# Shared expert in nine steps of 128 tokens with a contraction of 128 + 64, and the tokens of a pass found by one-hot products inside the loop

## Chip, cores and metric

The kernel runs on one core of a Trainium2 chip. The metric is the device time of one execution in microseconds (us); the time of a kernel is the median of several executions. TensorE is called PE, VectorE DVE, ScalarE ACT, GpSimd POOL, and the engine that issues most transfers SP.

## What is computed

One layer of a vision tower: patches to tokens, layer norm, attention with fake quantization, layer norm, and a mixture of experts. The change touches only the last part. There are 576 tokens of width 192, 128 experts of which each token takes 6 (at most 192 tokens for one expert), an inner width of 464 for a routed expert and of 928 for the shared one. All of it is float32.

```python
h = tok(x)
h = h + attn(layernorm(h))
h = h + ffn(layernorm(h))

def ffn(x):                                   # 576 x 192
    sig = sigmoid(x @ Wg.T)
    idx = top_k(sig + e_bias, 6)
    w = 2.5 * sig[idx] / sum(sig[idx])
    for e in range(128):                      # at most CAP = 192 tokens of each
        xb = x[tokens_of(e)]
        g, u = split(xb @ W_gate_up[e])
        routed[tokens_of(e)] += w_of(e) * ((silu(g) * u) @ W_down[e])
    shared = (silu(x @ Wsg) * (x @ Wsu)) @ Wsd
    return routed + shared
```

## The kernel before

**Up to the experts** (the first 131 us) the kernel does embedding, attention and the second layer norm, which writes z2 in six tiles of 96 tokens. PE turns z2, ACT copies it to z2T (L720), PE makes the router's logits.

**The shared expert** takes 12 steps (L1002): 96 tokens by half of the inner width. A step has four gate and up products (L940, contraction 96 + 96, 464 columns), four transposes of the product of two steps earlier (L950), and four down products (L961). ACT takes gate and up out of PSUM (L738, L748), POOL multiplies them (L514), ACT copies the transposed rows (L744, L745).

**Routing runs beside it on DVE.** After the top 6 of each token DVE counts the tokens of each expert, ranks the experts by count, and writes a table of which expert is worked on in which pass. Then it makes every expert's sorted list of tokens, 8 at a time: 24 rounds of a max (L1408) and 23 of a match and replace (L1410). PE picks the lists by rank at steps 9 and 12, and DVE turns them into row numbers (L1414 to L1455). POOL gathers the rows of the first pass (L536) when these are there.

**Between the two stages** PE turns the first rows (L1029), waits until the last shared rows are copied and a bank of PSUM is zeroed (L1458), and runs the first upper product (L1040). DVE reads four numbers into its registers (L1460, L1461, L1465), adds the residual h to the shared result (L1493), ACT stores that as the start of the sums (L771) and then takes the gate out of PSUM (L764).

**The loop over experts** has 13 passes (12 of the loop and one behind it). A pass works on one expert with up to 192 tokens and one with up to 64: an upper item of 128 rows and a lower one of 64 + 64 rows, the two halves of the lower one on two column halves of PE (L1046, L1047, L1071, L1072). Within a pass PE does: lower gate, transposes of the upper item, lower up, turning of the next rows, upper down (L1064), next upper gate (L1040), transposes of the lower item, next upper up, turning of the next rows, lower down. DVE makes the products (L1478), copies the transposed rows (L1482) and the results (L1486). POOL gathers rows (L536) and adds results to the sums in memory (L541, L546), each behind a copy of the row numbers (L531). SP loads the weights of later passes.

**At the end** SP reads the sums back, DVE adds them, and SP and ACT store the output.

All engines run instruction streams of their own, in the order in which they are written; semaphores join them. `value_load` reads a number from SBUF into a register of the engine, and what stands behind it waits for it.

Of the kernel before, what the change touches and what calls it, by code (L numbers as in the profile page):

```python
# [49 lines left out]
DOWN_FULL = 3  # L50
DOWN_REST = INNER - DOWN_FULL * 128
# [5 lines left out]
ROUNDS, ROUNDS_UPPER = CAP // 8, ROWS // 8  # L57
SUM_ROWS = TOKENS + TT
PASSES_MAX = max(E // 2, KEPT_MAX // (SMALL + 1))
RANKS = PASSES_MAX + 2  # L60


STEPS, LAG = 2 * NT, 2
W_STEP = 4
TABLE_ROUNDS, UPPER_ROUNDS = 4, 20
LISTS_STEP, KEPT_STEP, TABLES_STEP, UPPER_STEP, LOWER_STEP = 1, 3, 4, 9, 12


TABLE = E
RING = 2  # L70
NOWHERE = 65536.0
# [15 lines left out]
C_INDEX = C_HEADV + REP * SEQ  # L87
C_END = C_INDEX + 3


def constants():
# [16 lines left out]
    c[1:128, C_INDEX + 1] = NOWHERE  # L108
    c[REST:128, C_INDEX + 2] = SUM_ROWS
# [10 lines left out]
def vit_tower(nc, patches, conv_w, conv_b, pos_table, w_in, w_out, w_gate, e_bias,  # L120
              w_gate_up, w_down, ws_gate, ws_up, ws_down, consts, out):
# [6 lines left out]
    with ExitStack() as ctx:  # L128
# [8 lines left out]
        ident = cst[:, C_IDENT:C_IDENT + 128]  # L137
        ones = cst[:, C_ONES:C_ONES + 128]
        count = cst[:, C_COUNT:C_COUNT + TABLE]
        ident_b = keep("ident_b", [128, 128], BF16)  # L140
        steps_b = keep("steps_b", [TT, NT + 1, TT], BF16)
        ones_b = keep("ones_b", [128, 128], BF16)
        h = keep("h", [TT, NT, D])
        wg = keep("wg", [HALF, 2, E])
        bias = keep("bias", [TT, E])
        sh_gu = keep("sh_gu", [HALF, 2, 2, WIDE])
        sh_d = keep("sh_d", [128, 2, DOWN_FULL + 1, D])
# [63 lines left out]
        z2 = moe("z2", [TT, NT, D])  # L211
        z2T = moe("z2T", [HALF, 2, TOKENS])
# [7 lines left out]
        order = moe("order", [E, 2, TOKENS])  # L220
        lists = moe("lists", [E, CAP])
# [9 lines left out]
        left = moe("left", [128, 2, 2, RANKS])  # L231
        from_up = moe("from_up", [128, RANKS], I32)
        from_low = moe("from_low", [128, RANKS], I32)
        to_low = moe("to_low", [128, RANKS], I32)
        at = moe("at", [128, 4], I32)
        b_gu = moe("b_gu", [HALF, RING, 2 * WIDE])
        b_d = moe("b_d", [128, RING, (DOWN_FULL + 1) * D])
        s_g = moe("s_g", [HALF, 2, INNER])
        s_u = moe("s_u", [HALF, 2, INNER])
        s_d = moe("s_d", [128, DOWN_FULL + 1, D])  # L240
# [46 lines left out]
        z2_ready, z2T_done, z2T_ready = sem("z2_ready"), sem("z2T_done"), sem("z2T_ready")  # L287
        logits_done, sig_ready = sem("logits_done"), sem("sig_ready")
        mask_ready, lists_done, order_ready, kept_ready, kept_done = sem("mask_ready"), sem("lists_done"), sem("order_ready"), sem("kept_ready"), sem("kept_done")
        wsum_ready, w_ready = sem("wsum_ready"), sem("w_ready")  # L290
        upper_listed, lower_listed, listed_up, listed_low = sem("upper_listed"), sem("lower_listed"), sem("listed_up"), sem("listed_low")
        from_up_ready, from_low_ready = sem("from_up_ready"), sem("from_low_ready")
# [4 lines left out]
        sums_ready, sums_stored = sem("sums_ready"), sem("sums_stored")  # L297
# [12 lines left out]
        yy_done, bank_zeroed = sem("yy_done"), sem("bank_zeroed")  # L310
# [6 lines left out]
        def half_rows(dram, a):  # L317

            rows = TOKENS // 2
            return dram[a * rows:(a + 1) * rows, :].rearrange("(t p) d -> p t d", p=TT)  # L320

        def half_tiles(a):
            return slice(a * NT // 2, (a + 1) * NT // 2)

        def shared_turned(n):

            return (4, innerT[:, :, 0:TT]) if n == STEPS - 1 else (2, sh_iT[:, :, :])
# [19 lines left out]
        def _(sp):  # L347
# [8 lines left out]
            for i in range(2):  # L356
                part = slice(i * INNER, (i + 1) * INNER)
                sp.dma_start(sh_gu[:, i, :, 0:INNER], ws_gate[:, part].rearrange("(c p) n -> p c n", p=HALF)).then_inc(ld_shared, 16)
                sp.dma_start(sh_gu[:, i, :, INNER:WIDE], ws_up[:, part].rearrange("(c p) n -> p c n", p=HALF)).then_inc(ld_shared, 16)
                full = ws_down[i * INNER:i * INNER + DOWN_FULL * 128, :]  # L360
                sp.dma_start(sh_d[:, i, 0:DOWN_FULL, :], full.rearrange("(c p) n -> p c n", p=128)).then_inc(ld_shared, 16)
                sp.dma_start(sh_d[0:DOWN_REST, i, DOWN_FULL, :], ws_down[i * INNER + DOWN_FULL * 128:(i + 1) * INNER, :]).then_inc(ld_shared, 16)

            sp.wait_ge(z2_ready, NT)
            sp.dma_start(z_rows[0:TOKENS, 0:D].rearrange("(t p) d -> p t d", p=TT), z2[:, :, :]).then_inc(z_stored, 16)
# [15 lines left out]
            def load_big_d(e, slot):  # L381

                sp.dma_start(b_d[:, bass.ds(slot, 1), 0:DOWN_FULL * D].rearrange("p a (c n) -> p (a c) n", n=D),
                             w_down[bass.ds(e, 1), 0:DOWN_FULL * 128, :].rearrange("a (c p) n -> p (a c) n", p=128)).then_inc(big_d_loaded, 16)
                sp.dma_start(b_d[0:DOWN_REST, bass.ds(slot, 1), DOWN_FULL * D:(DOWN_FULL + 1) * D].rearrange("p a n -> p (a n)"),
                             w_down[bass.ds(e, 1), DOWN_FULL * 128:INNER, :].rearrange("a p n -> p (a n)")).then_inc(big_d_loaded, 16)
# [6 lines left out]
            def load_small_d(e):  # L393

                sp.dma_start(s_d[:, 0:DOWN_FULL, :], w_down[bass.ds(e, 1), 0:DOWN_FULL * 128, :].rearrange("a (c p) n -> p (a c) n", p=128)).then_inc(small_d_loaded, 16)
                sp.dma_start(s_d[0:DOWN_REST, DOWN_FULL, :], w_down[bass.ds(e, 1), DOWN_FULL * 128:INNER, :].rearrange("a p n -> p (a n)")).then_inc(small_d_loaded, 16)
# [9 lines left out]
            sp.wait_ge(big_d_loaded, 32)  # L406
            load_big_d(second, 1)

            with sp.Fori(0, more) as i:
# [18 lines left out]
                sp.wait_ge(big_d_loaded, 32 * (i + 2))  # L428
# [5 lines left out]
            for a in range(2):  # L434
                sp.dma_start(last[:, 0, half_tiles(a), :], half_rows(sums_up, a)).then_inc(last_loaded[a][0], 16)
            sp.wait_ge(lower_added, 16 * passes + 16)
            sp.nop()
            for a in range(2):
                for j in (1, 2):
                    sp.dma_start(last[:, j, half_tiles(a), :], half_rows(sums_low[(j - 1) * SUM_ROWS:(j - 1) * SUM_ROWS + TOKENS, :], a)).then_inc(last_loaded[a][j], 16)  # L440
            sp.wait_ge(last_added, 1)
            sp.dma_start(half_rows(out, 0), last[:, 0, half_tiles(0), :]).then_inc(stored[0], 16)
# [4 lines left out]
            sp.wait_ge(big_d_loaded, 32 * passes + 32)  # L447
            sp.sem_inc(all_landed, 1)
            for a in range(2):
                sp.wait_ge(stored[a], 16)  # L450
# [3 lines left out]
        def _(pool):  # L454
# [48 lines left out]
            for rows, added in ((sums_up, upper_added), (sums_low, lower_added)):  # L503
# [12 lines left out]
            for n in range(STEPS):  # L516
                shared_product(n)
                if n == 0:
                    pool.memset(xt[:], 0.0).then_inc(xt_zeroed, 1)
# [96 lines left out]
        def _(act):  # L616
# [110 lines left out]
            for n in range(STEPS + LAG):  # L727
# [5 lines left out]
                if n < STEPS:  # L733
                    act.wait_ge(sh_gu_done, 2 * n + 1)
                    if m >= 0:

                        act.wait_ge(sh_in_ready, m + 1)
# [854 lines left out]
```

## Time and profile before

| | us |
|---|---|
| median of 3 runs | 358.85 (357.49 to 360.09) |
| the profiled execution, its own time | 356.4 |
| its span | 354.4 |
| PE busy | 278.6 (79%) |
| DVE busy | 180.1 (51%) |
| POOL busy | 126.8 (36%) |
| ACT busy | 99.8 (28%) |

The span is what the trace shows; the execution took 2.0 us more. Busy shares are means over stages with different limits, so the prediction reads the trace stage by stage.

### The profile page before, as it was taken

The numbers are of one execution on the slowest core, as the hardware profiler recorded it, in microseconds if no ns is written. First come the engines' busy times: TensorE is split into PE (matmuls) and PEld (weight loads), VectorE is DVE, ScalarE is ACT, GpSimd is POOL, SyncE is SP. The second block draws the span as 40 slices with busy tenths as digits, with TensorE's granted clock in tenths as the row PEclk, the third lists the DMA queues.
The fourth block names the chain that finished last, engine by engine and source line by source line (L and its number), as shares of the span: only waits on it lengthen the run. The fifth ranks groups of instructions, "written<-read, shape, count | busy, mean of one in ns | idle before, by whom it ended". The sixth has DMA issues, their size and how long they took to land.

```text
span 354.4 us, 5362 instructions
## 1 busy us (share of the span) xinstructions
PE 278.6 (79%) x1499; PEld 168.3 (47%) x1503; DVE 180.1 (51%) x466; ACT 99.8 (28%) x207; POOL 126.8 (36%) x157
## 2 busy tenths in 40 slices
PE   4998930126376599999999899999999999999910
PEld 2775520124254164656656265555655554665510
DVE  0076599546458947599993233333343333333403
ACT  0053479242443154323332112111211111111100
POOL 8000000813000403252214346556556555555530
PEclk9899955555569699999999789999999999999965
DMA  7960000000000340019201468999999999888644
GB/s 258 257 139 1 0 0 1 2 0 0 0 2 1 93 132 2 0 44 287 69 0 36 127 150 217 253 220 265 223 236 235 236 230 247 229 222 222 157 101 105
DMA packets 34652, 44.29 MB, mean 125 GB/s; under 512 B 4259, under 2 KB 29890, under 8 KB 34638
## 3 DMA queue, kind: packets, MB, share of 16 engines
q1 hardware_dynamic: 27776, 36.38, 37.8%
q0 software_dynamic: 5680, 6.83, 10.0%
q10 hardware_dynamic: 1182, 0.91, 0.9%
q8 instruction: 7, 0.11, 0.1%
q14 instruction: 7, 0.06, 0.1%
HBM read 40.56 MB, written 5.73 MB: 131 GB/s over the span
## 4 chain that ended last, share of the span: by engine, by line
PE 63%; DVE 15%; issue 6%; DMA 6%; ACT 4%; POOL 3%; SPq 1%; DVEq 1%; ACTq 0%; POOLq 0%
PE ps L1046 12%; PE ps L940 11%; PE ps L1040 11%; PE ps L1071 5%; PE ps L1064 5%; PE ps L961 4%; DMA wi<-in_w_in 4%; PE ps L1053 3%; PE ps L847 2%; PE ps L807 2%; PE ps L1029 2%; DMA last<-sums_low 1%; DVE row L1265 1%; DVE row L1271 1%; DMA sums_low<-yrow,at 1%
## 5 line engine op out<-in xcount | busy, mean ns | idle before, releaser
L1046 PE MATMUL ps<-b_gu,xT 96*64 x104 | 47.2, 577 | 1.7 <-ACT xT L760 1.7
L1040 PE MATMUL ps<-b_gu,xT 96*128 (+1 forms) x104 | 44.6, 552 | 0.0
L940 PE MATMUL ps<-sh_gu,z2T 96*96 96x464 f32 x96 | 41.0, 554 | 0.0
L1482 DVE COPY innerT<-ps 128x512 f32<-128x512 f32 x26 | 18.0, 691 | 43.7 <-PE ps L1054 43.7
L536 POOL DMA_INDIRECT xt<-z_rows,at x28 | 29.8, 1065 | 20.8 <-POOL at L531 20.8
L764 ACT ACTIVATE silu_g<-ps 128x464 f32<-128x464 f32 x26 | 14.5, 557 | 68.9 <-PE ps L1047 34.1
L470 POOL PARTITION_ALL_REDUCE gm<-am x10 | 4.6, 464 | 78.8 <-DVE am L1361 13.8
L1478 DVE SCALAR_TENSOR_TENSOR inner<-ps,cur,silu_g 128x464 f32<-128x464 f32 x26 | 18.2, 701 | 26.4 <-PE ps L1047 14.9
L514 POOL TENSOR_TENSOR sh_i<-sh_g,sh_u 96x464 f32<-96x464 f32 x12 | 14.0, 1167 | 49.0 <-ACT sh_u L748 49.0
L541 POOL DMA_INDIRECT sums_up<-yrow,at x13 | 21.0, 1613 | 11.0 <-POOL at L531 11.0
L546 POOL DMA_INDIRECT sums_low<-yrow,at x13 | 20.9, 1605 | 11.2 <-POOL at L531 10.1
L807 PE MATMUL ps<-idle 128*128 128x512 bf16 x60 | 18.0, 456 | 8.6 <-DVEq L1364 6.7
L1047 PE MATMUL ps<-s_u,xT 96*64 96x464 f32 x52 | 24.6, 598 | 0.0
L1040 PEld LDWEIGHTS ps<-b_gu,xT 96*128 96x128 f32 x104 | 18.4, 189 | 11.0 <-issue 10.8
L760 ACT ACTIVATE xT<-ps 96x256 f32<-96x256 f32 x26 | 9.9, 380 | 47.3 <-PE ps L1029 47.2
L1047 PE MATMUL ps<-s_g,xT 96*64 96x464 f32 x52 | 22.7, 557 | 0.0
L1046 PEld LDWEIGHTS ps<-b_gu,xT 96*64 96x64 f32 x104 | 13.3, 139 | 18.5 <-issue 18.0
L1486 DVE COPY yrow<-ps 128x192 f32<-128x192 f32 x26 | 9.3, 357 | 23.2 <-PE ps L1064 12.3
L940 PEld LDWEIGHTS ps<-sh_gu,z2T 96*96 96x96 f32 x96 | 14.5, 163 | 12.5 <-issue 12.2
L1071 PE MATMUL ps<-b_d,innerT 128*64 (+1 forms) x104 | 19.7, 332 | 0.8 <-DVE innerT L1482 0.8
L1064 PE MATMUL ps<-b_d,innerT 128*128 (+1 forms) x104 | 19.9, 336 | 0.0
L1072 PE MATMUL ps<-s_d,innerT 128*64 128x192 f32 (+1 forms) x104 | 19.7, 332 | 0.0
(245 smaller groups left out, 528.3 us busy)
## 6 DMA issues: line engine op xcount, KB each, us to landing
b_gu<-in_w_gate_up SPq DMA_DIRECT2D x14, 696.0 KB, 7.4
s_g<-in_w_gate_up SPq DMA_DIRECT2D x13, 348.0 KB, 4.2
s_u<-in_w_gate_up SPq DMA_DIRECT2D x13, 348.0 KB, 5.2
b_d<-in_w_down SPq DMA_DIRECT2D x14, 288.0 KB, 3.4
s_d<-in_w_down SPq DMA_DIRECT2D x13, 288.0 KB
xp<-in_patches SPq DMA_DIRECT2D x6, 288.0 KB, 9.7
sums_low<-zrow POOLq DMA_DIRECT2D x1, 1008.0 KB
last<-sums_low SPq DMA_DIRECT2D x4, 216.0 KB, 3.8
```

What stands on the lines that cost most here:

```text
L536: pool.indirect_dma_start(xt[:, j, :], None, z_rows[:, :], bass.IndirectOffsetOnAxis(at[:, j:j + 1], 0), bounds_check=last_x, oob_is_err=F ...
L541: pool.indirect_dma_start(sums_up[:, :], bass.IndirectOffsetOnAxis(at[:, 2:3], 0), yrow[:, 0, :], None, bounds_check=last_up, oob_is_err=F ...
L546: pool.indirect_dma_start(sums_low[:, :], bass.IndirectOffsetOnAxis(at[:, 3:4], 0), yrow[:, 1, :], None, bounds_check=last_low, oob_is_err ...
L807: pe.matmul(ps[:, bank, :], idle[:, 0:128], idle[:, :], start=True, stop=True)
L940: mm = pe.matmul(ps[0:TT, up, 0:INNER], z2T[:, kc, t * TT:(t + 1) * TT], sh_gu[:, half, kc, up * INNER:(up + 1) * INNER], start=(kc == 0), ...
L1040: mm = pe.matmul(ps[:, up, 0:INNER], xT[:, kc, :], big_half(slot, up, kc), start=(kc == 0), stop=(kc == 1))
L1046: pe.matmul(ps[0:REST, up, 0:INNER], xT[:, kc, 0:REST], big_half(slot, up, kc), start=(kc == 0), stop=(kc == 1))
L1047: mm = pe.matmul(ps[REST:ROWS, up, 0:INNER], xT[:, kc, REST:ROWS], (s_g, s_u)[up][:, kc, :], start=(kc == 0), stop=(kc == 1))
L1064: mm = pe.matmul(ps[:, 3, 0:D], innerT[0:rows, c, :], big_down(slot, c, rows), start=(c == 0), stop=(c == DOWN_FULL))
L1071: pe.matmul(ps[0:REST, 3, 0:D], innerT[0:rows, c, 0:REST], big_down(slot, c, rows), start=(c == 0), stop=(c == DOWN_FULL))
L1072: mm = pe.matmul(ps[REST:ROWS, 3, 0:D], innerT[0:rows, c, REST:ROWS], s_d[0:rows, c, :], start=(c == 0), stop=(c == DOWN_FULL))
L1478: dve.scalar_tensor_tensor(inner[:], ps[:, 1, 0:INNER], cur[:, j:j + 1], silu_g[:], ALU.mult, ALU.mult).then_inc(inner_ready[j], 1)
```

## The change

**Shared expert.** It takes nine steps: eight of 128 tokens by half of the inner width, and a ninth with the last 64 tokens and both halves at once on two column halves. The contraction of 192 is split into 128 and 64 instead of 96 and 96. The 64 rows of the gate and those of the up product stand on the two row halves of PE (z2T has them twice, rows 0 to 63 and 64 to 127), and their two products follow one another. For this ACT copies the last 64 columns of z2 behind each row (L730), ahead of the copies to z2T. ACT copies transposed rows in one piece (116 x 512). The transposes and down products of steps 7 and 8 stand between the first products of the loop's first pass.

**Finding tokens.** The 24 rounds are gone. PE sums how many earlier tokens have an expert (`ranks`), DVE makes from it each token's place in each expert's list (`place`). For one pass, DVE compares the column of the pass's expert with 0 to 191 and 0 to 63 (`hot_of_big`, `hot_of_small`), PE multiplies this one-hot matrix with the token numbers (`ids`, 12 products with 3 columns), and DVE makes row numbers (`found_rows`, `list_rows`). The first three passes are found at steps 4 to 6 of the shared expert, each later one in the loop, three passes ahead. DVE's top of the loop has four value loads where it had two.

**Sums.** SP stores h as the start of the sums right after the layer norm; the shared result stays in SBUF and is added at the end. The zeroed bank and the addition ahead of the loop are gone. The down weights lie in 4 parts of 116 rows instead of 3 of 128 and one of 80, and take one transfer instead of two. At the end each sum is read back in three transfers instead of two.

```diff
-STEPS, LAG = 2 * NT, 2
+SHARED_TILES, SHARED_REST = TOKENS // ROWS, TOKENS % ROWS
+STEPS, LAG = 2 * SHARED_TILES + 1, 2
...
+            for half in range(2):
+                some = slice(3 * half, 3 * half + 3)
+                act.wait_ge(z2_ready, 3 * half + 3)
+                act.activation(z2[:, some, D:D + LOWER_D], z2[:, some, UPPER_D:D], ACT.Copy).then_inc(z2_twice, 1)
...
-                for kc in range(2):
-                    mm = pe.matmul(ps[0:TT, up, 0:INNER], z2T[:, kc, t * TT:(t + 1) * TT],
-                                   sh_gu[:, half, kc, up * INNER:(up + 1) * INNER], start=(kc == 0), stop=(kc == 1))
+                    pe.matmul(ps[:, 0, 0:INNER], z2T[:, 0, tokens], sh_gu[:, half, 0, :], start=True, stop=False)
+                    if n >= 1:
+                        pe.wait_ge(sh_u_ready, n)
+                    pe.matmul(ps[:, 1, 0:INNER], z2T[:, 0, tokens], sh_gu[:, half, 1, :], start=True, stop=False)
+                    pe.matmul(ps[:, 0, 0:INNER], z2T[0:LOWER_D, 1, tokens], sh_gu[0:LOWER_D, half, 2, :], start=False, stop=True)
+                    mm = pe.matmul(ps[:, 1, 0:INNER], z2T[LOWER_D:128, 1, tokens], sh_gu[LOWER_D:128, half, 2, :], start=False, stop=True)
...
+            def ids():
+                for item in range(2):
+                    for t in range(NT):
+                        mm = pe.matmul(ps[:, 6, 4 * item:4 * item + 3], one_hot[:, t, item * ROWS:(item + 1) * ROWS], ids_b[:, t, :], start=(t == 0), stop=(t == NT - 1))
+                mm.then_inc(ids_done, 1)
...
             pe.wait_ge(x_loaded[0], 16)
             turn_x(0)
-            pe.wait_ge(sh_y_ready, NT)
-            pe.wait_ge(bank_zeroed, 1)
-            keep_busy(BUSY_ITEMS)
+            shared_down(STEPS - 2)
+            shared_turn(STEPS - 1)
...
+                pe.wait_ge(one_hot_ready, i + 4)
+                pe.wait_ge(listed, i + 3)
+                pe.sem_inc(pe_passed, 1)
+                ids()
                 down_of_lower(slot, now)
...
-            def list_round(k):
-                link(dve.max(lists[:, some], order[:, k % 2, :]))
-                    link(dve.match_replace(order[:, (k + 1) % 2, :], lists[:, some], order[:, k % 2, :], 0.0))
+            def hot_of_big(big):
+                dve.tensor_tensor(one_hot[:, :, 0:CAP], place[:, :, bass.ds(big, 1)].to_broadcast([TT, NT, CAP]),
+                                  slot_b[:, :].unsqueeze(1).to_broadcast([TT, NT, CAP]), ALU.is_equal)
+            def found_rows():
+                dve.tensor_reduce(found[:, :], ps[:, 6, 0:8].rearrange("p (a b) -> p a b", a=2)[:, :, 0:3], AX.X, ALU.add).then_inc(found_ready, 1)
...
-            dve.wait_ge(sh_y_ready, NT)
-            dve.tensor_tensor(sh_y[:], sh_y[:], h[:], ALU.add).then_inc(sums_ready, 1)
...
+                dve.wait_ge(ids_done, i + 3)
+                hot_of_big(big_ahead)
+                hot_of_small(small_ahead)
+
                 dve.wait_ge(iT_done[1], now)
                 turned_inner(1)
```

PE, one step of the shared expert (the fourth and fifth of before), as it stood:

```order
L940 MATMUL ps<-sh_gu,z2T 96x464 x2
L950 MATMUL ps<-cst,sh_i 128x96 x3
L950 MATMUL ps<-cst,sh_i 80x96
L940 MATMUL ps<-sh_gu,z2T 96x464 x2
L961 MATMUL ps<-sh_d,sh_iT 96x192 x4
```

The same place in the changed kernel (step 4), with the products that find the tokens of the first pass behind it:

```order
L960 MATMUL ps<-sh_gu,z2T 128x464
L963 MATMUL ps<-sh_gu,z2T 128x464
L964 MATMUL ps<-sh_gu,z2T 128x464
L965 MATMUL ps<-sh_gu,z2T 128x464
L985 MATMUL ps<-cst,sh_i 116x128 x4
L996 MATMUL ps<-sh_d,sh_iT 128x192 x4
L1033 MATMUL ps<-ids_b,one_hot 128x3 x12
```

The transposes moved from between gate and up to behind both, and the 12 small products are new; they also stand in every pass of the loop, between the turning of the next rows and the lower down products.

DVE, the body of the loop before, from its top to the result of the upper item and the transposed rows of the lower one:

```order
L1465 TENSOR_LOAD tab
L1465 ISA x3
L1465 TENSOR_LOAD tab
L1465 ISA x2
L1482 COPY innerT<-ps 128x512
L1478 SCALAR_TENSOR_TENSOR inner<-ps,cur,silu_g 128x464
L1515 ISA
L1469 ISA
L1469 COPY cur<-xt 128x1
L1517 REGISTER_ALU
L1518 ISA
L1486 COPY yrow<-ps 128x192
```

DVE in the changed kernel, from the result of the upper item to the end of the body (at its top stand four TENSOR_LOAD rows of L1462):

```order
L1519 COPY yrow<-ps 128x192
L1466 ISA
L1466 TENSOR_TENSOR one_hot<-place,slot_b 96x6x192
L1471 ISA
L1471 TENSOR_TENSOR one_hot<-place,slot_b 96x6x64
L1515 COPY innerT<-ps 116x512
L1511 SCALAR_TENSOR_TENSOR inner<-ps,cur,silu_g 128x464
L1506 ISA
...
L1476 TENSOR_REDUCE found<-ps 128x2
L1481 ISA
L1481 TENSOR_SCALAR rows_at<-found,cst 128x2
L1482 ISA
```

The two comparisons stand between the result of the upper item and the copy of the lower item's transposed rows; the reduction and the row numbers stand behind the lower item's weights and ahead of its result.

## Rows read from the trace of the kernel before

**Rows 1.** Busy us of each engine by stage: PE, PEld, DVE, ACT, POOL, clock, DMA share, GB/s.
```profile
152.00:173.00 21.00, 21.00 (x90) 12.75 (x89) 20.14 (x41) 7.03 (x19) 8.20 (x7) 1.00 0.61 169
191.20:197.50 6.30, 4.32 (x14) 2.13 (x15) 2.18 (x4) 1.52 (x4) 3.19 (x3) 1.00 0.17 48
197.50:211.50 14.00, 13.96 (x60) 7.58 (x62) 3.87 (x11) 1.88 (x4) 4.44 (x7) 0.76 0.67 165
211.50:329.70 118.20, 118.20 (x666) 66.57 (x664) 41.38 (x99) 20.63 (x44) 67.34 (x89) 1.00 0.92 232
```
**Rows 2.** The chain that ended last, in time (start, us, what): shared expert.
```profile
131.66 6.23 PE ps L940 x16
...
161.61 1.30 PE ps L961 x8
162.91 1.56 PE ps L940 x4
...
166.36 1.30 PE ps L961 x8
...
188.11 1.30 PE ps L961 x8
```
**Rows 3.** The same chain between the stages; DVEq is DVE's sequencer.
```profile
193.19 0.31 DVEq L1465
...
193.81 0.30 DVEq L1465
...
194.65 1.33 DVE sh_y L1493
...
197.54 0.60 PE ps L1046
```
**Rows 4.** Timeline of one pass (start, us, engine, line): what sets its parts.
```profile
238.74 0.36 DVE L1486 COPY yrow<-ps 128x192 f32<-128x192 f32 x1 [0.88 <-PE ps L1064]
239.20 1.07 POOL L536 DMA_INDIRECT xt<-z_rows,at  x1 [0.82 <-POOL at L531]
240.74 0.69 DVE L1482 COPY innerT<-ps 128x512 f32<-128x512 f32 x1 [1.64 <-PE ps L1054]
241.32 1.61 POOL L541 DMA_INDIRECT sums_up<-yrow,at  x1 [0.85 <-POOL at L531]
...
242.41 0.38 PE L1071 MATMUL ps<-b_d,innerT 128*64 x1
...
243.77 0.55 PE L1046 MATMUL ps<-b_gu,xT 96*64 x1
243.77 0.55 PE L1047 MATMUL ps<-s_g,xT 96*64 96x464 f32 x1
...
245.42 0.55 PE L1053 MATMUL ps<-cst,inner 128*128 128x128 f32 x3
...
246.12 0.69 DVE L1482 COPY innerT<-ps 128x512 f32<-128x512 f32 x1 [1.78 <-PE ps L1054]
```
**Rows 5.** Timeline: six weight loads of 96x128 bf16, for products of one column.
```profile
138.19 0.24 PEld L975 LDWEIGHTS ps<-ones_b,mask 96*128 96x128 bf16 x6
```
**Rows 6.** Timeline: DVE on two SBUF tensors, and a POOL copy beside one.
```profile
43.59 1.96 DVE L1247 TENSOR_TENSOR k_blk<-k_q,headk_b 96x3456 bf16<-96x3456 bf16 x1
...
194.63 1.34 DVE L1493 TENSOR_TENSOR sh_y<-sh_y,h 96x1152 f32<-96x1152 f32 x1
...
194.88 1.14 POOL L531 COPY at<-from_up 128x1 int32<-128x1 int32 x1 [2.39 <-DVE cur L1469]
```
**Rows 7.** Timeline of ACT ahead of the shared expert, and a copy of 96 x 192.
```profile
127.44 1.30 ACT L720 ACTIVATE z2T<-ps 96x288 f32<-96x288 f32 x4 [2.66 <-PE ps L831]
...
133.39 0.55 ACT L738 ACTIVATE sh_g<-ps 96x464 f32<-96x464 f32 x1
134.81 0.55 ACT L748 ACTIVATE sh_u<-ps 96x464 f32<-96x464 f32 x1 [0.87 <-PE ps L940]
135.52 1.17 POOL L514 TENSOR_TENSOR sh_i<-sh_g,sh_u 96x464 f32<-96x464 f32 x1 [14.26 <-ACT sh_u L748]
```

More of the change, by code:

```diff
@@ L446, in _ @@
             sp.wait_ge(big_gu_loaded, 16 * passes + 16)
-            sp.wait_ge(big_d_loaded, 32 * passes + 32)
+            sp.wait_ge(big_d_loaded, 16 * passes + 16)
             sp.sem_inc(all_landed, 1)
-            for a in range(2):
-                sp.wait_ge(stored[a], 16)
+            sp.wait_ge(stored[0], 16)
+            sp.wait_ge(stored[1], 32)
         @block.gpsimd
@@ L575, in _ @@
                 landed_x = pool.snap(16 * soon)
-                for j, place in ((0, from_up), (1, from_low)):
+                for j in range(2):
+                    pool.wait_ge(listed, after)
                     pool.wait_ge(x_loaded[j], landed_x)
@@ L582, in _ @@
                     pool.sem_inc(pool_passed, 1)
-                    take(j, place, soon, after)
+                    take(j, soon, after)
                     pool.sem_inc(pool_passed, 1)
@@ L588, in _ @@
                         pool.sem_inc(pool_passed, 1)
-                        take(2, from_up, i, now)
+                        take(2, i, now)
                         pool.wait_ge(y_ready[0], now)
@@ L595, in _ @@
                         pool.sem_inc(pool_passed, 1)
-                        take(3, to_low, i, now)
+                        take(3, i, now)
                         pool.wait_ge(y_ready[1], soon)
@@ L602, in _ @@
             pool.sem_inc(pool_passed, 1)
-            take(2, from_up, more, passes)
+            take(2, more, passes)
             pool.wait_ge(lower_added, 16 * passes)
             pool.sem_inc(pool_passed, 1)
-            take(3, to_low, more, passes)
+            take(3, more, passes)
             pool.wait_ge(y_ready[0], passes)
@@ new lines, in _ @@
+            dve.wait_ge(tables_ready, 1)
+            dve.wait_ge(place_ready, 2)
+            for k in range(AHEAD):
+                if k:
+                    dve.wait_ge(ids_done, k)
+                hot_of_big(expert(k))
+                hot_of_small(expert(RANKS + k))
+                dve.wait_ge(ids_done, k + 1)
+                found_rows()
+                dve.wait_ge(found_ready, k + 1)
+                list_rows(k)
+            dve.memset(sh_y[0:ROWS - SHARED_REST, SHARED_TILES, :], 0.0).then_inc(rest_zeroed, 1)
@@ L1570, in halves, with upper_lower, shared_gate_up @@
         return np.ascontiguousarray(np.asarray(w).T.reshape(2, HALF, -1).transpose(1, 0, 2))
+    def upper_lower(w):
+        both = np.zeros((128, 2, w.shape[1]), np.float32)
+        both[:, 0, :], both[0:LOWER_D, 1, :] = w[0:UPPER_D], w[UPPER_D:D]
+        return both
+    def shared_gate_up(gate, up):
+        gate, up = (w.reshape(D, 2, 1, INNER) for w in (gate, up))
+        lower = np.concatenate([gate[UPPER_D:D], up[UPPER_D:D]], axis=0)
+        return np.concatenate([gate[0:UPPER_D], up[0:UPPER_D], lower], axis=2)
     x = np.asarray(x).reshape(IMAGES, CHANNELS, GRID, PATCH, GRID, PATCH).transpose(1, 3, 5, 0, 2, 4)
```

473 lines of the change are left out of this document (239 added, 234 removed).

## Prediction, made before the changed kernel had run

> **What bounds the kernel now.** I read the busy times by stage first, then the chain that ended last, then the timeline of one pass. In the shared expert PE is busy without a gap (21.00 of 21.00 us), at the full clock of 2.4 GHz [rows 1]. DVE is at 20.14 of 21.00 there, with the lists, but PE doesn't wait for it. In the loop PE is busy in all of 118.20 us: 11 passes of 10.75 us. So both stages are bound by PE, and only what PE does less, or waits less, counts there. Between them lies a stretch that PE doesn't bound: from 188.11, the start of the last but one group of down products [rows 2], to 197.54, the first lower product of the loop [rows 3]. DVE's four value loads (about 0.6 us each: 193.19 to 193.81) and its addition of 1.33 us stand on the chain there. The first pass then takes 14.00 us at a mean granted clock of 0.76, against 10.75 at 1.00 in every later one: 3.25 us are lost to the clock, behind the stretch in which PE was busy for only 4.32 of 6.30 us [rows 1].
>
> **The change, part by part.** I follow PE from 131.66, the start of the shared expert [rows 2].
>
> *Ahead of it.* ACT copies z2's last columns twice. The second copy stands ahead of four copies that take 1.30 us together, 0.33 each, and are on the path [rows 7]. I take 0.33 and a handover: 0.45 us. Start 132.1. Bounds: 0.1 (hidden behind PE's transposes) to 0.8 (both seen).
>
> *A full step.* Before, one took 166.36 - 161.61 = 4.75 us: two pairs of gate and up products of 1.56, four down products of 1.30 [rows 2], and 0.33 that is left for four transposes of 96 columns. A gate or up product takes 0.78 whatever its number of tokens is, for its 464 columns stream. After: two products of full contraction, 1.56; the two of 64 rows side by side, 0.78; transposes of 128 columns, 0.33 x 128/96 = 0.44; down 1.30. With 0.07 for changing the split of the array this is 4.15. No row shows two row halves at work. The nearest shows two column halves: L1046 and L1047 both start at 243.77 and both last 0.55 [rows 4], so I take the lower bound, 0.78 for the pair; the upper is 1.56.
>
> The Trainium skill (TensorEngine Tiling (Array Packing), Key Properties) says that changing the tiling mode drains TensorE. The trace prices such a change, full array after column halves, at little: from the last of four lower products (243.77 + 4 x 0.39 = 245.33) to the transposes at 245.42 pass 0.09 us [rows 4].
>
> *The start.* Step 0 ends at 134.5. PE then waits for ACT's gate copy (0.55), since gate and up now end together: 0.75. Step 1 with its transposes, which wait for the up copy and for POOL (0.55, 1.17) [rows 7], ends at 138.1. The 27 small products of `ranks` stand for 18 before. Six of that kind take 0.24, so 0.04 each [rows 5], 0.053 with 128 columns: 1.5 us at most. That is 139.6. The masks are there, as before, so nothing new waits.
>
> *Steps 2 to 8.* 7 x 4.15 = 29.05, 0.4 for the two small table products, and three times `ids`. One `ids` is 12 weight loads of 96 x 128 with 3 columns: 12 x 0.04 = 0.48 by rows 5. Together 170.6. DVE is not late: without the lists it has 20.14 of 21 us free [rows 1], and a round of comparing and listing (1.9 + 0.8 + two value loads of 0.6) fits a step of 4.15 + 0.5. The rows of the first pass are gathered from about step 5 on and have 10 us to land.
>
> *The junction.* No wait of PE on a zeroed bank or on the addition is left, and the work beside it covers ACT's copies: 0.3 for value loads, turning 0.3, down of step 7 1.3, transposes 0.45, upper products 3.1, turning 0.3, down of step 8 2.6 (eight products one after the other). 170.6 + 8.35 = 178.95. The loop begins at about 179.0 instead of 197.54: 18.5 us less.
>
> *The clock.* PE is now never idle for more than about 0.75 us ahead of the loop, so I expect the full clock in the first pass: 3.25 less. In the rows it came behind the stretch with PE at 4.32 of 6.30 us [rows 1].
>
> *The loop.* `ids` adds 0.48 to PE in each of 12 passes; nothing hides it, as PE is full. DVE's two extra value loads add 1.2 at the top. There the copy of the transposed rows waited for PE and began at 246.12, 2.35 us into the pass; with 1.2 more it begins at 3.55 at worst and ends at 4.24, and PE wants it at about 4.2 (its lower up products and the turning end then): 0 to 0.1. The comparisons cover 1152 and 384 elements. DVE took 1.34 for 1152 in float32 and 1.96 for 3456 in bfloat16 [rows 6], so 0.9 to 1.9. They stand where DVE was idle for 1.64 ahead of the copy of the lower item's transposed rows (240.74), which PE needs only at 242.41, and 0.48 later now [rows 4]. Even at 1.9 they are covered; with no cover they would cost 12 x 1.9 = 23 us. The reduction and the row numbers (about 0.8) stand beside the lower down products of 1.3. I take 0.12 for all waits: 0.6 a pass, 7.2 us for 12.
>
> *The rest.* Transposes, down products and down weights keep their columns and bytes, with two DMA issues of SP less in a pass. The last pass has no `ids`. The reading back has two more issues of SP on the path and one addition less: between -1 and +1, taken as 0. h is stored early, beside idle DMA.
>
> **Sum.** 18.5 + 3.25 - 7.2 = 14.55 off the span of 354.4: 339.9, and 341.9 for the profiled execution's 356.4. The median stands 2.45 above that execution, so I forecast 358.85 - 14.55 = 344.3.
>
> **Rivals.**
> 1. *The row halves don't run side by side.* For it: no row shows it. Against it: the column halves do. Nine steps become 0.78 longer, 7.0 us: 351.3. Chance 0.10.
> 2. *The clock falls all the same*, in the first pass or at the thin start of the shared expert, where PE waits and then has small products only. 3.25 more: 347.6. Chance 0.12.
> 3. *DVE is late in the loop*, by value loads that don't begin before its last copy ends, or since part of the comparisons meets POOL. 0.6 more a pass: 351.5. Chance 0.14.
> 4. *DVE and POOL exclude each other, and the loop is bound by them* (the side of slower). The comparisons read two SBUF tensors. When DVE added two such tensors at 194.63, POOL's copy beside it took 1.14 us, until DVE had ended [rows 6]. In a pass the comparisons begin when POOL gathers (239.20, 1.07) and adds (241.32, 1.61) [rows 4]. If each waits for the other, the big comparison ends at 239.2 + 1.07 + 1.34 = 241.6, the small one behind the adding, which then is 1.6 long, at 243.8, and the copy of the transposed rows at 244.5. PE wants it at 242.9: 1.6 us, and a pass costs 0.6 + 1.6 = 2.2 more. 12 x 2.2 = 26.4 against the 21.75 won: 363.5. It decides from 1.8 us a pass on. Against it: the gather itself may not need the port, only the copy of 0.2 ahead of it. Chance 0.06.
>    The Trainium skill (SBUF — State Buffer, Terms) says that DVE and GpSimd hold a shared port pair for a full instruction and that the loser blocks. The trace agrees for the copy; whether an indirect DMA counts, no row shows.
> 5. *Two of 1 to 3 together:* 355 to 359. Chance 0.08. *Better than 340* (the pass grows by less than 0.4, no wait at the start): 0.02.
>
> My forecast holds with 0.48. A change of 1% is about what a measurement of this kernel can tell from none. Cases 1 to 3, the forecast and the better case are faster by over 1%: 0.86. Case 5 is within 1%: 0.08. Case 4 is slower: 0.06. The range of 340 to 353 takes in the forecast and cases 1 to 3 and leaves out 0.16; its low end is the forecast with `ids` at 0.3 us, its high end case 1 or 3 with the read-back 1 us longer.
>
> **What the profile after would show.** The loop starts at 179 (row halves serial: 186). L964 and L965 start together. The clock is 1.00 between 132 and the end of the loop. A pass is 11.35 us; if it is 12 or more, the copy of transposed rows or the comparisons will stand ahead of PE's idle time, and POOL's DMA_INDIRECT rows will be longer than 1.07 and 1.61. I am wrong if PE waits in the shared expert for one-hot matrices or row numbers, or if the loop grows by more than 1.8 us a pass.

## The result, and the profile after

| | before | after |
|---|---|---|
| median (lowest to highest), us | 358.17 (356.79 to 360.09) | 399.13 (397.16 to 400.45) |
| ratio, 95% interval | | 1.117 [1.111, 1.122] |
| span of the profiled execution | 354.4 | 398.4 |

The changed kernel is slower by 11.7%. The forecast was 344.3, with 340 to 353 as its range. Some executions are over 1.5% slower than the fastest of their kernel; the ratios leave these out, the medians do not.

First the slices of the page of the changed kernel: busy tenths in 40 slices of 10 us each, TensorE's clock, the DMA engines' share, and GB/s.

```profile
PE   4999610344938899999967995995994996898740
PEclk9998955555597999999995995797698699599585
DMA  7830000000003304633583865847658478377325
GB/s 247 246 102 2 0 1 0 2 0 0 2 0 112 90 0 119 174 110 93 126 203 98 192 163 138 198 115 171 162 121 194 121 166 191 108 169 170 105 67 156
```

From 200 us on PE has dents, the clock falls in the same slices or the next ones, and DMA swings between 98 and 203 GB/s. The busy times by stage of the changed kernel (columns as in [rows 1]) put figures on it:

```profile
134.50:170.00 35.50, 34.84 (x205) 20.29 (x203) 18.29 (x76) 13.28 (x26) 14.66 (x15) 1.00 0.34 87
170.00:182.00 12.00, 12.00 (x67) 7.76 (x68) 0.90 (x3) 4.07 (x9) 3.67 (x6) 1.00 0.27 80
182.00:187.00 5.00, 4.92 (x27) 2.12 (x25) 0.77 (x2) 0.92 (x3) 0.57 (x1) 1.00 0.36 99
200.00:371.00 171.00, 139.40 (x762) 75.79 (x760) 64.31 (x151) 19.68 (x42) 73.84 (x87) 0.84 0.66 157
```

Up to 187 the kernel runs in the way that was forecast: PE all but full, the clock at 1.00, the wait between the stages gone. The loop is what [rows 1] do not show: PE busy for 139.40 of 171 us, 0.84 for the clock, and 157 GB/s where there were 232. By the timeline of PE, the first lower products of the loop's first pass, and those of the pass behind the loop, stand at

```profile
181.91 0.60 PE L1075 MATMUL ps<-b_gu,xT 96*64 x1
...
371.19 1.03 PE L1075 MATMUL ps<-b_gu,xT 96*64 x1 [3.85 <-DMA s_g<-in_w_gate_up]
```

so 12 passes took 189.28 us, 15.77 each, against (329.69 - 197.54) / 12 = 11.01 before. The group of these products, and what PE waited for in it, with the one-hot products of DVE below:

```profile
L1075 PE MATMUL ps<-b_gu,xT 96*64 x104 | 64.6, 758 | 31.8 <-DMA s_g<-in_w_gate_up 31.8
L1466 DVE TENSOR_TENSOR one_hot<-place,slot_b 96x1152 bf16<-96x1152 bf16 x15 | 20.4, 1357 | 1.7 <-issue 1.7
L1471 DVE TENSOR_TENSOR one_hot<-place,slot_b 96x384 bf16<-96x384 bf16 x15 | 8.2, 547 | 0.0
```

In nine waits PE stood 31.8 us for the small item's gate weights. The same products took 758 ns in the mean where they take 559 in the first experiment below: part of them ran at the lower clock of 1.2 GHz, as the 0.84 of the loop says. The page's issues tell that the gate weights land in 11.4 us now; the page of before has 4.2 for the same 348 KB.

```profile
s_g<-in_w_gate_up SPq DMA_DIRECT2D x13, 348.0 KB, 11.4
s_u<-in_w_gate_up SPq DMA_DIRECT2D x13, 348.0 KB, 9.1
```

The timeline of SP's queue over one and a half passes (start, us that the issue held the queue) shows what stands ahead of them:

```profile
238.75 0.30 SPq L398 DMA_DIRECT2D s_d<-in_w_down  x1
241.93 3.46 SPq L388 DMA_DIRECT2D b_d<-in_w_down  x1
247.47 3.34 SPq L393 DMA_DIRECT2D s_g<-in_w_gate_up  x1
251.64 0.32 SPq L393 DMA_DIRECT2D s_u<-in_w_gate_up  x1
252.36 0.33 SPq L383 DMA_DIRECT2D b_gu<-in_w_gate_up  x1
260.30 0.30 SPq L398 DMA_DIRECT2D s_d<-in_w_down  x1
260.82 0.41 SPq L388 DMA_DIRECT2D b_d<-in_w_down  x1
263.31 3.24 SPq L393 DMA_DIRECT2D s_g<-in_w_gate_up  x1
```

Most issues take 0.3 to 0.4 us. Three hold the queue for over 3 us, and each stands behind transfers of down weights (116 partitions): b_d at 241.93 behind s_d, s_g at 247.47 and 263.31 behind b_d. Not every issue behind one is held: b_d at 260.82 took 0.41. The loads of a pass move the bytes that they moved before. What differs is the down weights' shape: 116 partitions.

**Theory 1** is made of that. The Trainium skill (DMA: Bandwidth & Descriptors, Why a DMA increments its semaphore by 16 and not by 1) says that a transfer is spread over the largest number of engines up to 16 that divides the outer dimension of both sides: 16 for 128 or 80 partitions, but 4 for 116 = 4 x 29, and from SP's queue always the lowest-numbered ones. By it, those four move 87 KB of a pass's gate and up weights (1392 / 16) and 696 / 4 = 174 KB of down weights, 261 KB, where each engine had 130. **Theory 2:** the one-hot products and POOL's work hold each other up, and the DMA is late as a consequence. **Theory 3:** the products with 3 columns break PE's rhythm, and the clock does the rest.

### The profile page after: what moved, and what is told of

Read it like the earlier page. It is cut to its first block, busy times and chain, and to the rows that moved or that the text cites. A ratio compares the mean times of both kernels' runs of the same rounds, so it can differ in the third digit from the quotient of the medians.

```text
span 398.4 us, 5712 instructions
## 1 busy us (share of the span) xinstructions
PE 295.3 (74%) x1639; PEld 173.3 (43%) x1639; DVE 174.9 (44%) x462; ACT 94.5 (24%) x186; POOL 130.8 (33%) x154
## 4 chain that ended last, share of the span: by engine, by line
PE 48%; DMA 22%; DVE 12%; issue 7%; SPq 5%; ACT 3%; POOL 2%; POOLq 0%; DVEq 0%
DMA s_g<-in_w_gate_up 18%; PE ps L1075 10%; PE ps L1069 5%; PE ps L830 4%; PE ps L1092 3%; PE ps L996 3%; PE ps L1082 2%; PE ps L860 2%; PE ps L1098 2%; PE ps L964 2%; SPq L388 2%; PE ps L960 2%; DMA xp<-in_patches 2%; SPq L379 2%; PE ps L963 2%
## 5 line engine op out<-in xcount | busy, mean ns | idle before, releaser
L1075 PE MATMUL ps<-b_gu,xT 96*64 x104 | 64.6, 758 | 31.8 <-DMA s_g<-in_w_gate_up 31.8
L1515 DVE COPY innerT<-ps 116x512 f32<-116x512 f32 x26 | 17.8, 686 | 76.6 <-PE ps L1082 62.5
L528 POOL COPY at<-rows_at 128x1 int32 (+1 forms) x54 | 15.4, 286 | 75.6 <-DVE cur L1502 61.2
L1511 DVE SCALAR_TENSOR_TENSOR inner<-ps,cur,silu_g 128x464 f32<-128x464 f32 x26 | 18.2, 701 | 38.9 <-PE ps L1069 21.0
L1076 PE MATMUL ps<-s_g,xT 96*64 96x464 f32 x52 | 32.3, 759 | 0.0
L1092 PE MATMUL ps<-b_d,innerT 116*128 x104 | 23.6, 379 | 0.2 <-issue 0.2
L1069 PEld LDWEIGHTS ps<-b_gu,xT 96*128 96x128 f32 x104 | 18.5, 191 | 10.8 <-issue 10.8
L521 POOL TENSOR_TENSOR sh_i<-sh_g,sh_u 128x464 f32<-128x464 f32 x9 | 10.5, 1172 | 35.5 <-ACT sh_u L747 25.2
L1092 PEld LDWEIGHTS ps<-b_d,innerT 116*128 116x128 f32 x104 | 20.8, 231 | 2.4 <-issue 2.4
L1082 PEld LDWEIGHTS ps<-cst,inner 128*116 128x116 f32 x104 | 13.4, 152 | 19.3 <-issue 19.2
L1466 DVE TENSOR_TENSOR one_hot<-place,slot_b 96x1152 bf16<-96x1152 bf16 x15 | 20.4, 1357 | 1.7 <-issue 1.7
L1098 PE MATMUL ps<-b_d,innerT 116*64 x104 | 19.7, 332 | 0.8 <-DVE innerT L1515 0.8
## 6 DMA issues: line engine op xcount, KB each, us to landing
s_g<-in_w_gate_up SPq DMA_DIRECT2D x13, 348.0 KB, 11.4
```

Source lines behind the costliest of these rows:

```text
L1069: mm = pe.matmul(ps[:, up, 0:INNER], xT[:, kc, :], big_half(slot, up, kc), start=(kc == 0), stop=(kc == 1))
L1075: pe.matmul(ps[0:REST, up, 0:INNER], xT[:, kc, 0:REST], big_half(slot, up, kc), start=(kc == 0), stop=(kc == 1))
L1076: mm = pe.matmul(ps[REST:ROWS, up, 0:INNER], xT[:, kc, REST:ROWS], (s_g, s_u)[up][:, kc, :], start=(kc == 0), stop=(kc == 1))
L1082: mm = pe.transpose(ps[0:DOWN_ROWS, 2, c * ROWS:(c + 1) * ROWS], inner[:, c * DOWN_ROWS:(c + 1) * DOWN_ROWS], ident)
L1092: mm = pe.matmul(ps[:, 3, 0:D], innerT[:, c, :], big_down(slot, c), start=(c == 0), stop=(c == DOWN_PARTS - 1))
L1098: pe.matmul(ps[0:REST, 3, 0:D], innerT[:, c, 0:REST], big_down(slot, c), start=(c == 0), stop=(c == DOWN_PARTS - 1))
```

## The experiments

Of each kernel that changes the DMA alone, this table gives the mean of the 12 passes, from the starts of the first lower products in its timeline as above. The KB on the busiest DMA engine are of weights alone, an estimate by that rule of the Trainium skill.

| kernel | KB on the busiest engine | us a pass | us, median |
|---|---|---|---|
| before | 130 | 11.01 | 358.2 |
| 10: after, a quarter of the down bytes | 130 | 11.26 | 341.7 |
| 1: after, 112 + 4 | 135 | 11.26 | 343.0 |
| 3: after, 104 + 12 | 141 | 11.26 | 341.7 |
| 7: after, b_d 116, s_d 112 + 4 | 198 | 12.71 | 365.4 |
| 2: before, 116 + 12 | 229 | 13.48 | 393.5 |
| after | 261 | 15.77 | 399.1 |
| 11: after, 116 from ScalarE's queue | 261 | 15.08 | 392.2 |
| 4: after, 58 + 58 | 435 | 22.41 | 482.6 |

The traces bear out how many engines a load gets. They record the increments that each load's semaphore receives: 16 for gate weights of 96 partitions (208 for 13 loads), 5 for a transfer of 116 (65 for the 13 of s_d, 70 for the 14 of b_d), 3 for one of 58 (78 for 26), 21 for a pair of 112 + 4 (273 for 13) and 27 for a pair of 104 + 12 (351 for 13). Those are the engines by that rule, 16, 4, 2, 16 + 4 and 13 + 12, and one increment more for each transfer that gets fewer than 16 engines. A transfer of 116 from ScalarE's queue (run 11) has 5 as well. That the few engines are the same ones for all loads is not in the traces; the sums of the table take it from that rule of the Trainium skill.

**1. The down loads in two transfers, 112 + 4.**

```diff
+DOWN_CUTS = ((0, 112), (112, DOWN_ROWS))
...
-                sp.dma_start(s_d[:, :, :], w_down[bass.ds(e, 1)].rearrange("a (c p) n -> p (a c) n", p=DOWN_ROWS)).then_inc(small_d_loaded, 16)
+                for a, b in DOWN_CUTS:
+                    sp.dma_start(s_d[a:b, :, :], w_down[bass.ds(e, 1)].rearrange("a (c p) n -> p (a c) n", p=DOWN_ROWS)[a:b]).then_inc(small_d_loaded, 16)
```

(b_d and the shared expert's down weights likewise; waits count 32.)

> The changed kernel with each load of down weights (routed and shared) as two transfers, of 112 and of 4 partitions, in place of one of 116. Bytes, layout and everything on the engines stay. Theory 1, the 116-partition transfers are slow: a pass falls from about 16 us to 11.2 us (an undisturbed pass of the changed kernel), the waits for s_g and SP's long issues go away, TensorE is busy without a gap in the loop at clock 1.00, and with the loop's start at 182 the kernel takes 343 to 350 us. The Trainium skill, DMA: Bandwidth & Descriptors, in its section on why a DMA increments its semaphore by 16, says that a transfer goes to as many engines, 16 at most, as divide its outer dimension: 4 for 116 partitions, 16 for 112. Theory 2, the one-hot products of VectorE and GpSimd's work get in each other's way in the loop: nothing of that changes, 395 to 403 us. Theory 3, the third product of the pass (the ids) breaks TensorE's rhythm, the clock falls and all else is a consequence: 395 to 403 us too.

342.97 us (340.32 to 344.02), ratio to before 0.961 [0.955, 0.966]. One transfer cut in two takes some 56 us off the changed kernel. Its slices, its stretch of the loop, and three of its groups:

```profile
PE   3998941032639288999999999999999999999910
PEclk9999895555556969999999999999999999999985
DMA  7940000000000043009902799999999988988535
```
```profile
200.00:319.00 119.00, 119.00 (x774) 69.17 (x772) 64.48 (x151) 20.05 (x43) 68.17 (x86) 1.00 0.95 225
```
```profile
L1079 PE MATMUL ps<-b_gu,xT 96*64 x104 | 45.5, 559 | 0.0
L537 POOL DMA_INDIRECT xt<-z_rows,at x28 | 32.3, 1153 | 21.0 <-POOL at L532 21.0
L1470 DVE TENSOR_TENSOR one_hot<-place,slot_b 96x1152 bf16<-96x1152 bf16 x15 | 20.8, 1385 | 1.7 <-issue 1.7
```

PE is full for 119 us at 1.00 and 225 GB/s, and the one-hot products take what they took (1385 ns, 1357 in the changed kernel). Theories 2 and 3 would have had this kernel at 395 to 403: both fall. With this kernel as the measure, the 171 us from 200 on in the changed one split up: they are 171 / 15.77 = 10.84 passes, which need 10.84 x 11.18 = 121.2 us of a full PE. 31.6 us were idle, and by this estimate the other 139.4 - 121.2 = 18.2 were lost to the lower clock.

**2. The kernel before, with 116.** The 128-partition part of its down loads in two, 116 + 12:

```diff
+                for a, b in ((0, 116), (116, 128)):
+                    sp.dma_start(s_d[a:b, 0:DOWN_FULL, :], w_down[bass.ds(e, 1), 0:DOWN_FULL * 128, :].rearrange("a (c p) n -> p (a c) n", p=128)[a:b]).then_inc(small_d_loaded, 16)
```

> The kernel before, with its 128-partition transfer of the down weights (three blocks) cut in two, 116 and 12 partitions, for both experts of a pass; the 80-partition rest as it is. Bytes and layout stay. Theory 1: 116 partitions load four of the sixteen DMA engines with 2 x 261 / 4 = 130 KB of a pass besides their share of 87 KB of the gate and up weights and some 12 KB of the rest, 229 KB against 261 KB in the changed kernel, whose pass takes 16 us: 14 us a pass in place of 10.75, the kernel 395 to 415 us, TensorE waiting for gate weights with SP's issues at microseconds. Theories 2 and 3, which need the ids in the loop: 356 to 362 us.

393.47 us (389.83 to 396.95), ratio 1.108 [1.100, 1.116]; passes of 13.48 us where 14 were expected, and a median just under the 395 to 415 expected. The loss appears in a kernel without one-hot products or `ids`, so the rest of the change isn't needed for it. PE's stretch in its loop:

```profile
212.00:363.00 151.00, 134.37 (x679) 72.00 (x677) 42.66 (x103) 21.03 (x45) 69.74 (x92) 0.91 0.72 180
```

**8. Its control,** the kernel before with the same cut at 112 + 16.

> The kernel before with its 128-partition down transfers cut at 112 + 16 in place of 116 + 12: one transfer more for each expert as in the run at 116, and each part's rows a multiple of 16. Theory 1 (which rows, not how many transfers): 355 to 359 us. If the further transfers and SP's issues cost: near the 393 us of the run at 116.

358.05 us, ratio 1.005 [1.000, 1.010]. A third transfer for each expert costs nothing that matters; how the rows are cut does.

**3 and 4. Other cuts of the changed kernel:** `DOWN_CUTS` at 104 and at 58.

> The changed kernel with the down loads cut at 104 + 12 partitions. Theory 1 by the rule (8 engines for 104, 12 for 12): 87 + 78 + 6 = 171 KB of a pass on the busiest engines, by 261 KB in 16 us that is 10.5 us, about the 11.2 us that TensorE's work takes: 345 to 360 us. If instead any transfer short of 128 partitions or any second transfer costs: 370 us and more. Theories 2 and 3: 395 to 403 us.

341.65 us (two executions), under the 345 to 360 expected; the loop's passes are as in run 1. The expectation miscounted the engines: the largest divisor of 104 up to 16 is 13 and not 8, and the 27 increments above are those of 13 + 12. So the busiest engines have 87 + 624 / 13 + 72 / 12 = 141 KB and not 171, hardly more than the 135 of run 1. The run shows that a transfer need not have a multiple of 16 rows. What loads between 141 and 198 KB cost was not tried.

> The changed kernel with the down loads cut at 58 + 58 partitions. Theory 1 by the rule (2 engines for 58 = 2 x 29): 696 / 2 + 87 = 435 KB of a pass on two engines, by 261 KB in 16 us that is 27 us a pass, and the kernel 520 to 590 us. If it is the number of rows of one transfer that matters and not its divisors, two transfers of 58 are no worse than one of 116: at most 403 us. Theories 2 and 3: 395 to 403 us.

482.57 us. Two transfers of 58 are far worse than one of 116, as theory 1 says alone; but the pass took 22.41 us, not 27. My rate was too low: 435 KB in 22.41 us are 19.4 KB per us, against 16.5 in the changed kernel. That the changed kernel has stretches in which those engines have nothing queued would explain it, but is not shown. SP's queue in this kernel, start and us held (x2 is the pair of transfers):

```profile
304.25 9.06 SPq L402 DMA_DIRECT2D s_d<-in_w_down  x2
313.59 8.17 SPq L391 DMA_DIRECT2D b_d<-in_w_down  x2
324.00 1.96 SPq L396 DMA_DIRECT2D s_g<-in_w_gate_up  x1
```

17 of a pass's 22 us are issues of down weights that wait.

**7. Only s_d and the shared weights split, b_d as one transfer of 116.**

> The changed kernel with the loads of the small item's and the shared expert's down weights split 112 + 4, those of the big item (b_d) as one transfer of 116 partitions. If the four engines' bytes of a pass set it (87 of gate and up + 87 of b_d + some 6 of s_d = 180 KB, by 261 KB in 16 us 11.0 us, just what TensorE's pass of 11.2 us hides), nearly all comes back: 342 to 352 us. If each 116-partition transfer costs something of its own, half comes back: 366 to 376 us.

365.38 us (two executions, 361.26 and 369.49, 2% apart); the pass of 12.71 is of the first. Neither figure was met: it lies between them. The expectation's sum had an error of mine: 112 partitions over 16 engines are 336 / 16 = 21 KB, so the busiest engines have 87 + 87 + 21 + 3 = 198 KB and not 180. At the changed kernel's 16.5 KB per us that is 12.0 us, near 12.71. The group of the gate products has 13.6 us of waiting left, where the changed kernel had 31.8:

```profile
L1078 PE MATMUL ps<-b_gu,xT 96*64 x104 | 48.1, 586 | 13.6 <-DMA s_g<-in_w_gate_up 13.6
```

**10. 116 partitions, a quarter of the bytes.**

```diff
+                sp.dma_start(dst, w_down[bass.ds(e, 1), 0:DOWN_ROWS, :].rearrange("a p n -> p (a n)")).then_inc(done, 16)
```

> The changed kernel with its 116-partition transfers, which in the loop move only the first of the four blocks (rows 0 to 115 of the 464) of each expert's down weights, 87 KB in place of 348; the other three blocks are left out, and stay those of the first two passes. If the bytes on four engines set it: 87 + 2 x 87 / 4 = 130 KB of a pass on them, as little as with 112 + 4, so 341 to 346 us. If a transfer of 116 partitions costs by its form or by its issue, whatever it moves: near 399 us.

341.65 us (two executions), a pass of 11.26. The transfers still get 5 increments each (65 for 13, 70 for 14), so they still go to 4 engines. A 116-partition transfer costs nothing by its form here; it costs by the bytes that it puts on few engines.

**11. The same transfers from ScalarE's queue.**

```diff
+                act.wait_ge(yy_done, 2 * (i + 1))
+                act.dma_start(s_d[:, :, :], w_down[bass.ds(small, 1)].rearrange("a (c p) n -> p (a c) n", p=DOWN_ROWS)).then_inc(small_d_loaded, 16)
+                act.wait_ge(big_d_loaded, 16 * (i + 2))
+                act.dma_start(b_d[:, bass.ds(i % RING, 1), :].rearrange("p a (c n) -> p (a c) n", n=D),
+                              w_down[bass.ds(big, 1)].rearrange("a (c p) n -> p (a c) n", p=DOWN_ROWS)).then_inc(big_d_loaded, 16)
```

> The changed kernel with the 116-partition transfers of the down weights in the loop issued by ScalarE in place of SyncE, at the same point (behind the pass's last down product); nothing is left out. If the four engines' bytes are the limit, the pass stays between 261 KB / 19 KB per us (the rate of the run at 58 + 58) = 13.7 us and the 16 of the changed kernel: 373 to 399 us. If SyncE's queue is the limit, since its long issues of down weights hold up the gate weights behind them, the pass falls to TensorE's 11.2: 341 to 350 us.

392.20 us (two executions), a pass of 15.08, inside what theory 1 gave. SP's queue is free of the down weights here, none of its issues in the loop takes over 1 us, and yet only 0.7 of the 4.5 us a pass comes back; the wait has moved. Its waits' longest row:

```profile
ACT silu_g L762 <- DMA b_d<-in_w_down: 96.4, 11, 14.6
```

ACT now stands ahead of its gate function until the previous b_d has landed, up to 14.6 us. As this wait is itself new on ACT, like two value loads ahead of it, the run shows that another queue doesn't help as written, not how far a queue without any such wait would get; that was not tried.

**5. The price of finding rows in the loop:** run 1's kernel without one-hot products, `ids`, found and listed rows.

> The split kernel (112 + 4) without the finding of rows in the loop: no one-hot products, no ids on TensorE, no found and listed rows; GpSimd takes the rows of pass 1 for every later pass, so the rows of passes from the third on are not found and the output is another. It prices the work that the change put into the loop. If only TensorE's 12 small products of a pass count, a pass falls from 11.18 to 10.75 us (what it is in the kernel before), 12 passes give 5 us, the kernel 337 to 339 us. If the one-hot products hold up VectorE or GpSimd on the path, it is more: 333 us or less. If they are free altogether, 343.

337.63 us; passes of 10.73 in place of 11.18 us. The finding costs PE's 0.45 us a pass and nothing besides: 12 x 0.45 = 5.4, and the medians of this run and run 1 are 5.3 us apart.

**6. Both 64-row products on one row half,** in run 1's kernel.

```diff
-                    mm = pe.matmul(ps[:, 1, 0:INNER], z2T[LOWER_D:128, 1, tokens], sh_gu[LOWER_D:128, half, 2, :], start=False, stop=True)
+                    mm = pe.matmul(ps[:, 1, 0:INNER], z2T[0:LOWER_D, 1, tokens], sh_gu[0:LOWER_D, half, 2, :], start=False, stop=True)
```

> The split kernel (112 + 4) with both 64-row products of a full step of the shared expert on rows 0 to 63 of the array (the product with the right half of the up weights is left out, the left half's weights are used in its place). If the two halves run at the same time in the split kernel, as their starts in the trace say, the pair goes from 0.97 to 2 x 0.78 us, 8 full steps give 4.7 us: 346 to 349 us. If they only start together and share the array's time, nothing changes: 343.

348.08 us, ratio 0.976 [0.971, 0.981]. The pair in run 1 (first fence, timeline) and here (second fence, chain):

```profile
147.61 0.65 PE L968 MATMUL ps<-sh_gu,z2T 64*128 64x464 f32 x1
147.62 0.65 PE L969 MATMUL ps<-sh_gu,z2T 64*128 64x464 f32 x1
148.11 0.55 PE L968 MATMUL ps<-sh_gu,z2T 64*128 64x464 f32 x1
148.11 0.55 PE L969 MATMUL ps<-sh_gu,z2T 64*128 64x464 f32 x1
```
```profile
148.89 0.97 PE ps L968 x2
149.86 0.78 PE ps L969 x2
```

Side by side 0.97 us, one after the other 1.75. From the shared expert's start to the loop's it is 54.3 us here and 48.2 in run 1: 6.1 for the eight full steps, or 0.77 each. The row halves do run at the same time.

**9. A gap ahead of the loop,** in run 1's kernel.

```diff
+            for k in range(8):
+                act.activation(late_by[:, :], sh_gu[:, 0, 0, :], ACT.Copy).then_inc(act_late, 1)
+                act.wait_ge(act_late, k + 1)
             turned_rows(1)
```

> The split kernel (112 + 4) with eight further copies of 464 columns on ScalarE ahead of its copy of the second turned rows, right before the loop; nothing is left out. TensorE ends its down products at 182.3 us and then has to wait for that copy, about 2.7 us (8 x 0.6 + 0.4 behind 179.7). If the low clock of the first pass before the change came from the idle time of TensorE ahead of it, the granted clock falls in the first pass here too, to 1.2 GHz for some us: the gap of 2.7 and up to 3.25 more, 347 to 349 us. If the clock has nothing to do with the gap: 2.7 more and the clock at 1.00, 345.7 us.

346.82 us, 3.85 more than run 1. Of its two forecasts the one with the clock (347 to 349) was too high by 0.2 and the other (345.7) too low by 1.1; but its executions lie between 343.97 and 349.27, so the trace has to decide. The stages around the gap, columns as in [rows 1]:

```profile
182.00:186.00 4.00, 1.54 (x8) 0.50 (x8) 0.00 (x0) 2.38 (x5) 0.00 (x0) 1.00 0.13 37
186.00:190.00 4.00, 4.00 (x14) 1.36 (x12) 0.69 (x1) 0.56 (x1) 0.00 (x0) 0.57 0.36 89
190.00:194.00 4.00, 4.00 (x21) 2.90 (x20) 2.91 (x6) 0.94 (x2) 1.87 (x2) 1.00 0.67 170
```

PE is idle for 2.96 us ahead of 184.46. The granted clock is still 1.00 up to 186, 0.57 in the mean of the next 4 us, which is mostly the level of 1.2 GHz, and 1.00 again from 190. From the shared expert's start to the loop's last pass it is 187.67 us here and 183.33 in run 1: 4.34 more, of which 1.4 are not the gap. So the clock does follow the idle time, but this gap costs 1.4 us by it, less than the 3.25 of the junction before.

## Why the prediction was wrong

**The step that failed** is in "The rest": "Transposes, down products and down weights keep their columns and bytes, with two DMA issues of SP less in a pass". The bytes do stay. But it counted bytes and issues, not how a transfer's shape spreads the bytes over the DMA engines: with 116 partitions the DMA, not PE, set the loop. It cost 398.4 - 341.1 = 57 us of span (runs 1, 2, 4 and 10 against the changed kernel). The sum put that term at nothing without a price. None of the five rivals was about the DMA. The sign for a pass of 12 us or more named the copy of the transposed rows or the comparisons as what PE would wait for; what stands there is the load of s_g, for 31.8 us. A row could have raised the question: the DMA share was 0.92 in the loop already [rows 1], though the share alone does not decide, as run 1 has 0.95 and loses nothing. The rule of the Trainium skill named above (DMA: Bandwidth & Descriptors) gives twice the bytes on the busiest engines, 261 KB against 130. The pace of before, 130 KB in a pass of 10.75 us or 12.1 KB per us, is a lower bound, and at it 261 KB need 21.6 us. So anything up to a doubled pass was open, and "slower" should have been a rival with a chance of its own.

**Point by point, on run 1's kernel,** which has all of the change but the single transfer. Its span is 341.1, where the sum said 339.9; its median of 342.97 is 0.961 of before, and the forecast 344.3 is 0.959 of before.

- *Ahead.* The shared expert starts at 133.5 to 133.8 in both profiles and not at 132.1. I can't lay this on the copies of z2: the ten profiled kernels that have them start it between 131.3 and 134.8, and the three that don't between 131.5 and 135.4. What the copies cost is below what one profile shows.
- *Row halves:* right in kind (run 6), 0.97 instead of 0.78 us for the pair. The four transposes take 0.58 instead of 0.44. With both a full step takes 4.43 us instead of 4.15, by the chain of the changed kernel:

```profile
145.04 1.30 PE ps L996 x8
146.35 0.78 PE ps L960 x2
147.13 0.78 PE ps L963 x2
147.91 0.58 PE ps L964
148.50 0.38 PE ps L964
148.88 0.58 PE ps L985 x4
149.47 1.30 PE ps L996 x8
```

- *The start of the loop:* 181.9 and 181.7 instead of 179.0. From the shared expert's start, 48.2 us against the 46.9 that I had; before it was 66.0. So 17.9 us were won there; the forecast's 18.5 was net of 0.45 ahead of the start, or 19.0 on this stretch.
- *The clock:* at 1.00 in the first pass, as forecast. That pass still takes 12.1 us and not 11.2, since the last down products of the shared expert reach into it (181.69 to 182.5 in run 1). 14.00 - 12.11 = 1.9 us were won, or 2.3 without the `ids` that the sum counts apart, not 3.25. The clock was right, and what the first pass gains by it was set too high by 0.9.
- *The loop:* a pass of 11.18 to 11.22 instead of 11.35, since `ids` takes 0.45 (run 5) and no wait comes with it. The one-hot products took 1.36 us, inside my 0.9 to 1.9, and were covered. "Whether an indirect DMA counts", which rival 4 left open, run 1's trace answers in the main: of 12 gathers that lie beside a one-hot product for over 1 us, ten take 1.06 or 1.07 us as they do alone, and two take 2.20 and 2.25.
- *The end,* taken as 0: from the last pass's start to the span's end it is 24.2 us in run 1 and 24.7 before.
- *Rivals:* 1 (row halves one after the other) is ruled out by run 6, 3 and 4 (DVE late, DVE and POOL) by run 5. Rival 2, the clock, did not come ahead of the loop's waits: it stood at 1.00 up to 200 us; run 9 shows that a gap would have brought it.

**The better kernel.** Runs 1 and 3 beat both: 342.97 us, 3.9% less than before and 14% less than the change as made. For a use of it, run 1's cut is the plain one.

## What to carry to other kernels

When the partition count of a tile that is loaded from memory changes, work out how many DMA engines the transfer gets before calling its bytes unchanged; a multiple of 16 with a small rest in a second transfer lost nothing here (run 1), nor did the further issue (run 8). Price the bytes on the busiest engine against what the bounding engine has to do in the same pass. And a wait of PE can cost more than its own length, as products behind it run at the lower clock: here 31.6 us idle and some 18 us slow.

## What the runs showed of the hardware

- Loads of 116 partitions in place of 112 + 4, same bytes: 157 GB/s in the loop instead of 225, 15.77 us a pass instead of 11.26. 58 + 58: 22.41 us. 104 + 12: 11.26, as with 112 + 4. By the estimated KB on the busiest engine up to 141 cost nothing, and from 198 on the pass grows with them, at 15.6 (198 / 12.71) to 19.4 KB per us.
- Increments on a load's semaphore: 16 with 96 partitions, 5 with 116, 3 with 58, 21 with 112 + 4, 27 with 104 + 12.
- An issue on SP's queue in the loop takes 0.3 to 0.4 us, but 1.2 to 4.0 us in 20 places of the changed kernel, where transfers of 116 partitions stand ahead of it on the same queue, and a pair of 58 up to 9.06. With a quarter of the down bytes (run 10), or with the down weights on ScalarE's queue (run 11), none takes over 1 us. The gate weights behind them land 11.4 us after their issue instead of 4.2.
- 64-row products on the two row halves start within 0.01 us of one another, and the pair takes 0.97 us against 1.75 on one half.
- A gap of 2.96 us ahead of full work: the granted clock is 1.00 at first, then 0.57 in the mean of 4 us, and 1.4 us are lost by it.
